# Subtracting the maxima from eight tiles at once, bucket bits on partitions, two padded value buffers

**Profile.** The page is one execution under the profiler, slowest core; times in us unless marked ns, Lnnn a source line. Parts: engine busy times, 40 slices in busy tenths (PEclk is TensorE's granted clock), DMA queues, the critical chain, the costliest instruction groups (busy, mean ns, idle before and its releaser), DMA issues. The chain is left out here.

```text
span 1506.2 us, 20294 instructions
## 1 busy us (share of the span) xinstructions
PE 1272.1 (84%) x5508; PEld 534.7 (36%) x5600; DVE 1251.3 (83%) x4043; ACT 1062.6 (71%) x1349; POOL 1297.8 (86%) x553
## 2 busy tenths in 40 slices
PE   3566898889888988989888988888899898888896
PEld 1112233343343434334343433434343343433343
DVE  4988999989797998979799798979989798988420
ACT  2254778778786877878687787868778786768741
POOL 1698989899898989999898998989898998999910
PEclk8577899999999999999999999999999999999999
DMA  5533343424434342443434244343524334342100
GB/s 144 161 119 116 110 142 110 137 84 126 119 107 134 110 137 85 124 123 105 134 111 139 81 124 122 106 134 110 147 83 135 114 96 140 112 123 73 56 8 7
DMA packets 89410, 167.53 MB, mean 111 GB/s; under 512 B 18128, under 2 KB 54224, under 8 KB 89296
## 3 DMA queue, kind: packets, MB, share of 16 engines
q1 hardware_dynamic: 89296, 166.23, 37.4%
HBM read 150.71 MB, written 15.47 MB: 110 GB/s over the span
## 5 line engine op out<-in xcount | busy, mean ns | idle before, releaser
L916 POOL TENSOR_TENSOR logits<-max_row,logits 128x2048 f32<-128x2048 f32 x256 | 1157.0, 4546 | 101.2 <-DMA max_row<-max_scratch 97.3
L741 DVE CUSTOM_DVE_ANT_0 logits<-s_bank,coeff 128x512 f32<-128x512 f32 x1024 | 695.7, 680 | 0.0
L955 ACT ACTIVATE logits<-logits 128x1024 f32<-128x1024 f32 x512 | 521.3, 1052 | 223.1 <-POOL logits L916 222.0
L706 DVE TENSOR_SCALAR coeff<-brow,bcol 128x516 bf16<-128x516 bf16 x1024 | 484.6, 473 | 137.8 <-PE s_bank L519 116.3
L519 PE MATMUL s_bank<-mov_stack,stat_stack 128*128 128x512 bf16 x932 | 313.8, 395 | 67.4 <-DVE rowmax L741 53.5
L539 PE MATMUL aux_bank<-logits,v_pad 128*32 128x512 f32 x2048 | 277.3, 664 | 80.7 <-ACT logits L955 72.2
L654 PE MATMUL f_bank<-hid_b,h_sb 128*128 128x512 f32 x512 | 244.3, 599 | 5.9 <-ACT hid_b L1036 5.0
L644 PE MATMUL f_bank<-hid_a,h_sb 128*128 128x512 f32 x512 | 244.5, 598 | 1.7 <-DVE hid_a L837 1.7
L519 PEld LDWEIGHTS s_bank<-mov_stack,stat_stack 128*128 128x128 bf16 x1024 | 98.1, 99 | 387.5 <-DVE rowmax L741 212.6
L539 PEld LDWEIGHTS aux_bank<-logits,v_pad 128*32 128x32 f32 x2048 | 61.5, 117 | 205.9 <-issue 205.9
L644 PEld LDWEIGHTS f_bank<-hid_a,h_sb 128*128 128x128 f32 x512 | 93.5, 190 | 96.5 <-issue 80.8
(11 more groups left out here) (93 smaller groups left out, 965.8 us busy)
## 6 DMA issues: line engine op xcount, KB each, us to landing
max_row<-max_scratch SPq DMA_DIRECT2D x128, 512.0 KB, 3.7
brow<-bucket_scratch SPq DMA_DIRECT2D x64, 522.0 KB
mov_stack<-q_scratch SPq DMA_DIRECT2D x192, 96.0 KB
stat_stack<-q_scratch SPq DMA_DIRECT2D x192, 96.0 KB
max_scratch<-rowmax_T SPq DMA_DIRECT2D x512, 1.0 KB
q_scratch<-q_parts SPq DMA_DIRECT2D x16, 384.0 KB, 4.6
x_in<-in_x SPq DMA_DIRECT2D x16, 256.0 KB, 4.3
q_scratch<-q_parts SPq DMA_DIRECT2D x16, 256.0 KB, 5.1
```

The source lines that it names most:

```text
L706: nc.vector.tensor_scalar(coeff[:, k % 3, :].rearrange("p (r n) -> p r n", r=ROW_RUNS), brow[:, h // 4 % 2, h % 4, :, 0:RUN], bcol[:, b % ...
L741: nc.vector.tensor_tensor_reduce(out=logits[:, ring(b, k), :], in0=tile_bank(k)[:], in1=coeff[:, k % 3, 0:SEQ], scale=float(E) ** -0.5, sc ...
L916: nc.gpsimd.tensor_tensor(tiles, max_row[:, m % 2, n, :].unsqueeze(1).broadcast_to([P, ST, SEQ]), tiles, ALU.subtract).then_inc(below_max_ ...
L955: nc.scalar.activation(logits[:, first:first + 2, :], logits[:, first:first + 2, :], ACT.Exp, scale=-1.0).then_inc(probs_done, 1)
```

**Old kernel.**

| | before |
|---|---|
| median of 3 runs | 1505.57 us |
| the profiled execution's own time | 1508.44 us |
| its span in the trace | 1506.2 us |
| GpSimd (POOL) busy | 1297.8 us, 86% |
| TensorE (PE) busy | 1272.1 us, 84% |
| VectorE (DVE) busy | 1251.3 us, 83% |
| ScalarE (ACT) busy | 1062.6 us, 71% |
| DMA engines busy | 37.4% of 16 |

**Reference program.**

```python
q = (x @ Wq.T + bq).reshape(B, S, H, Dh)          # x is the normalised input; B 16, S 512, H 16, Dh 8
v = (x @ Wv.T + bv).reshape(B, S, H, Dh)
qa = jnp.concatenate([q, jnp.ones((B, S, H, 1), q.dtype)], axis=-1)
proj = jnp.einsum('bshe,en->bshn', qa, hyperplanes)        # 6 hyperplanes
bits = (proj >= 0).astype(jnp.int32)
buckets = jnp.einsum('bshn,n->bsh', bits, 2 ** jnp.arange(NH, dtype=jnp.int32))
...
scores = jnp.einsum('bhsd,bhtd->bhst', q, q) / jnp.sqrt(jnp.float32(E))
same = (b_hs[:, :, :, None] == b_hs[:, :, None, :]).astype(scores.dtype)
coeff = NB - 2 + same                                      # 62, or 63 in the same bucket
attn = jax.nn.softmax(scores * coeff, axis=-1)
out = jnp.einsum('bhst,bhtd->bhsd', attn, v)
...
x = x + _layernorm(attention(_layernorm(x)))
x = x + _layernorm(ffn(_layernorm(x)))   # ffn: silu(x w1) * (x w2), two gelu layers 512x512, w3
```

**Change tried.** GpSimd subtracts a whole group (eight tiles) in one operation, and the ring has 48 tiles, so a group never crosses its end. The copy of the negated mean and of the variance plus epsilon goes from GpSimd to ScalarE. The hyperplane projection is one matmul with (hyperplane, head) on 96 partitions; VectorE adds the bias and compares in one operation, and two small matmuls with powers of two give the bucket as a column and as a row. VectorE adds the bias of the values straight into one of two padded buffers; ScalarE's copy into a single one is dropped. Many slots move, those of the transfers among them. The scratch for dynamic transfers is set to 4096 bytes.

```diff
-X_RSTD_SLOT = 46
-X_NORM_SLOT = 50
+X_PREPARE_SLOT = 43
+X_RSTD_SLOT = 48
+X_NORM_SLOT = 49
...
-SUB_LAG = 13
-EXP_LAG = 18
+SUB_SLOT = 10
+EXP_SLOTS = (12, 14, 14, 15)
-RING = 44
+RING = 48
...
-LOAD_SLOT = 4
-Q_STORE_SLOT = 9
-FIRST_XNT_SLOT = 2
-FIRST_Q_STORE_SLOT = 14
-X_LOAD_SLOT = 3
+LOAD_SLOT = 3
+Q_STORE_SLOT = 22
+FIRST_XNT_SLOT = 17
+FIRST_Q_STORE_SLOT = 34
+X_LOAD_SLOT = 30
+STACK_SLOT = 5
...
-                    sp.wait_ge(below_max_done, GROUP * (b * GROUPS + m - 1))
+                    sp.wait_ge(below_max_done, b * GROUPS + m - 1)
...
-                    if attend and k % QT == 0 and k // QT + 1 < QUADS:
+                    if attend and k % QT == STACK_SLOT and k // QT + 1 < QUADS:
                         quad = k // QT + 1
...
-                    if project and k == (QUADS - 1) * QT:
+                    if project and k == (QUADS - 1) * QT + STACK_SLOT:
...
-                        pe.wait_ge(v_pad_done, b + 1)
+                        pe.wait_ge(v_added, b + 1)
...
+                    nc.tensor.matmul(projection_bank(p, 0)[0:NH * H, :], hyper_sb[:], qT[:], start=True,
+                                     stop=True).then_inc(proj_psum, 1)
+                if k == BCOL_SLOT:
+                    pe.wait_ge(weights_made, 1)
+                    pe.wait_ge(bits_done, p + 1)
+                    for t in range(ST):
+                        last = nc.tensor.matmul(projection_bank(p, 0)[:, t * H:(t + 1) * H], bitsT[:, t * P:(t + 1) * P],
+                                                weights16[:], start=True, stop=True)
+                    last.then_inc(bcol_psum, 1)
...
-                    for t in range(ST):
-
-                        last = nc.tensor.matmul(projection_bank(p, 2)[0:H, t * P:(t + 1) * P], bcol16[:, t, :], ident16[:],
-                                                start=True, stop=True)
-                    last.then_inc(brow_psum, 1)
+                    nc.tensor.matmul(projection_bank(p, 2)[0:H, :], weights16[:], bitsT[:], start=True,
+                                     stop=True).then_inc(brow_psum, 1)
...
+                    nc.vector.tensor_tensor(v_pad[:, p % 2, :, :, 0:DH],
+                                            projection_bank(p, 1)[:].rearrange("p (t h d) -> p t h d", t=ST, d=DH),
+                                            bv_sb[:].rearrange("p (h d) -> p h d", d=DH).unsqueeze(1).broadcast_to([P, ST, H, DH]),
+                                            ALU.add).then_inc(v_added, 1)
...
+                    nc.vector.tensor_scalar(bitsT[:], projection_bank(p, 0)[0:NH * H, :], hbias_sb[:], 0.0, ALU.add,
+                                            ALU.is_ge).then_inc(bits_done, 1)
...
-                nc.gpsimd.tensor_scalar(shift[:], mv[:, :, 0], -1.0, 0.0, ALU.mult, ALU.add).then_inc(var_done, 1)
-                nc.gpsimd.tensor_scalar(var[:], mv[:, :, 1], EPS, 1.0, ALU.add, ALU.mult).then_inc(var_done, 1)
-                pool.wait_ge(var_done, 2 * n)
+                pool.wait_ge(prepared, n)
                 nc.gpsimd.tensor_tensor(out_[:], var[:], minus_half[:], ALU.pow).then_inc(done, 1)
...
-            def subtract(b, h):
-
-                m, n = divmod(h, GROUP)
-                if n == 0:
-                    pool.wait_ge(maxima_loaded[m % 2], 16 * (b * GROUPS // 2 + m // 2 + 1))
-                pool.wait_ge(logits_done, b * TILES + (h + 1) * ST)
-                tiles = logits[:, ring(b, h * ST):ring(b, h * ST) + ST, :]
-                nc.gpsimd.tensor_tensor(tiles, max_row[:, m % 2, n, :].unsqueeze(1).broadcast_to([P, ST, SEQ]), tiles,
+            def subtract(b, m):
+
+                pool.wait_ge(maxima_loaded[m % 2], 16 * (b * GROUPS // 2 + m // 2 + 1))
+                pool.wait_ge(logits_done, b * TILES + (m + 1) * GT)
+                first = ring(b, m * GT)
+                tiles = logits[:, first:first + GT, :].rearrange("p (h t) n -> p h t n", h=GROUP)
+                nc.gpsimd.tensor_tensor(tiles, max_row[:, m % 2].unsqueeze(2).broadcast_to([P, GROUP, ST, SEQ]), tiles,
                                         ALU.subtract).then_inc(below_max_done, 1)
...
-            def exponential(b, h, pair):
-
-                act.wait_ge(below_max_done, b * H + h + 1)
-                first = ring(b, h * ST) + 2 * pair
+            def exponential(b, m, n):
+
+                act.wait_ge(below_max_done, b * GROUPS + m + 1)
+                first = ring(b, m * GT) + 2 * n
                 nc.scalar.activation(logits[:, first:first + 2, :], logits[:, first:first + 2, :],
                                      ACT.Exp, scale=-1.0).then_inc(probs_done, 1)
+
+            def prepare(mv, var, shift, ready, done, n):
+
+                act.wait_ge(ready, n)
+                nc.scalar.activation(var[:], mv[:, :, 1], ACT.Identity, bias=eps[:])
+                nc.scalar.activation(shift[:], mv[:, :, 0], ACT.Identity, scale=-1.0).then_inc(done, 1)
...
-                        act.wait_ge(v_pad_clear, 2)
-                        nc.scalar.copy(v_pad[:, :, :, 0:DH], v_next[:]).then_inc(v_pad_done, 1)
...
-    nc = bacc.Bacc("TRN2", target_bir_lowering=False, num_devices=1)
+    nc = bacc.Bacc("TRN2", target_bir_lowering=False, num_devices=1, dynamic_dma_scratch_size=4096)
```

More of the change, by code:

```diff
@@ L52 @@
 EPS = 1e-5
[L55 to L63, removed]
+GATE_SLOTS = (43, 46, 49, 50)
+UP_SLOTS = (47, 48, 51, 52)
+FIRST_HIDDEN_SLOTS = (55, 57, 58, 59, 61, 61, 63, 64, 66, 66, 70, 71, 73, 73, 73, 75)
+SECOND_HIDDEN_SLOTS = (80, 80, 81, 82, 82, 82, 86, 87, 90, 91, 91, 91, 94, 97, 97, 98)
+SILU_SLOTS = (43, 48)
+MULTIPLY_SLOTS = (45, 47, 51, 52)
+OUTPUT_SLOTS = (102, 102, 103, 105)
+FIRST_GELU_SLOTS = (63, 70)
+SECOND_GELU_SLOTS = (86, 97)
 F_BANKS = 3
@@ L70 @@
 OUTPUT_BANK = 2
-PV_LAGS = (36, 36, 37, 37)
+PV_LAGS = (36, 36, 36, 37)
 COPY_LAG = 35
@@ L76 @@
 DIVIDE_LAGS = (38, 39)
-X_STATS_SLOT = 32
-X_MOMENTS_SLOT = 33
-X_RSTD_SLOT = 46
-X_NORM_SLOT = 50
-XNT_COPY_SLOT = 53
+X_STATS_SLOT = 35
+X_MOMENTS_SLOT = 41
+X_PREPARE_SLOT = 43
+X_RSTD_SLOT = 48
+X_NORM_SLOT = 49
+XNT_COPY_SLOT = 54
 XNT_SLOT = 59
-Q_COPY_SLOT = 55
+Q_COPY_SLOT = 59
 Q_SLOT = 60
-Q_HIGH_SLOT = 55
-V_SLOT = 30
+Q_HIGH_SLOT = 57
+V_SLOT = 32
 V_ADD_SLOT = 32
 Q_REST_SLOT = 61
-PROJ_SLOT = 27
-PROJ_ADD_SLOT = 28
-BITS_SLOT = 28
+PROJ_SLOT = 24
+BITS_SLOT = 26
 Q_MIDDLE_SLOT = 59
[L97 to L107, removed]
+BCOL_SLOT = 28
+BCOL_COPY_SLOT = 28
+Q_LOW_SLOT = 62
+ROW_SLOT = 42
+ROW_COPY_SLOT = 37
+ATT_STATS_SLOT = 23
+ATT_MOMENTS_SLOT = 24
+ATT_PREPARE_SLOT = 24
+ATT_RSTD_SLOT = 29
+ATT_NORM_SLOT = 29
 RESIDUAL_SLOT = 32
-Y1_STATS_SLOT = 35
-Y1_MOMENTS_SLOT = 36
+Y1_STATS_SLOT = 32
+Y1_MOMENTS_SLOT = 34
+Y1_PREPARE_SLOT = 33
 Y1_RSTD_SLOT = 36
[L112 to L118, removed]
+Y1_NORM_SLOT = 36
+YNT_SLOT = 42
+YNT_COPY_SLOT = 37
+FFN_SLOT = 41
+END_STATS_SLOT = 43
+END_MOMENTS_SLOT = 48
+END_PREPARE_SLOT = 50
 END_RSTD_SLOT = 52
 END_NORM_SLOT = 56
-Y2_SLOT = 57
-SUB_LAG = 13
-EXP_LAG = 18
+Y2_SLOT = 59
+SUB_SLOT = 10
+EXP_SLOTS = (12, 14, 14, 15)
 S_BANKS = 4
-RING = 44
+RING = 48
 GROUP = 2
@@ L129 @@
 STORE_SLOT = 2
[L130 to L134 removed]
+LOAD_SLOT = 3
[3 more added lines that the diff above has]
+X_LOAD_SLOT = 30
 ROW_STORE_SLOT = 42
[L136 to L137 removed]
+STACK_SLOT = 5
+X_RES_SLOT = 45
+OUT_SLOT = 62
 def sandwich_kernel(nc, x, wqT, bq, wvT, bv, hyper_blocks, hyper_bias, w1T, w2T, h1T, h2T, scales, w3T, w3_s, out):
@@ L163, in sandwich_kernel @@
         hyper_sb = sb("hyper_sb", [P, NH * H])
-        hbias_sb = sb("hbias_sb", [P, NH, H])
-        pow2_sb = sb("pow2_sb", [P, NH, H])
+        hbias_sb = sb("hbias_sb", [NH * H, 1])
+        weights_sb = sb("weights_sb", [NH * H, H])
+        weights16 = sb("weights16", [NH * H, H], BF16)
         w1_sb = sb("w1_sb", [P, HID])
@@ L202, in sandwich_kernel @@
         max_row = sb("max_row", [P, 2, GROUP, SEQ])
-        v_pad = sb("v_pad", [P, ST, H, VW])
+        v_pad = sb("v_pad", [P, 2, ST, H, VW])
         oT = sb("oT", [P, SEQ])
@@ L206, in sandwich_kernel @@
         spare = sb("spare", [P, 1])
+        eps = sb("eps", [P, 1])
         table_warm = sb("table_warm", [P, 1])
@@ L251, in sandwich_kernel @@
         v_psum = sem("v_psum")
-        v_next_done = sem("v_next_done")
+        v_added = sem("v_added")
         proj_psum = sem("proj_psum")
-        proj_done = sem("proj_done")
+        weights_built = sem("weights_built")
+        weights_made = sem("weights_made")
         bits_done = sem("bits_done")
         bcol_done = sem("bcol_done")
-        bcol16_done = sem("bcol16_done")
+        bcol_psum = sem("bcol_psum")
         brow_psum = sem("brow_psum")
@@ L328, in groups_at @@
                 return [(i, m - 1)]
[L329 to L339, removed]
+            if step == 0 and m < 1 and feed:
+                return [(i - 1, GROUPS - 1 + m)]
             return []
@@ L581, in project_step @@
                         pe.wait_ge(att_done, (p - 1) * QUADS)
-                    for t in range(ST):
```

(104 more changed lines are left out.)

28 lines of the change are left out of this document (6 added, 22 removed).

**Estimate beforehand.** The prediction took GpSimd to bound the steady part: 35 us from small operations plus 25 us from subtractions made 60, less 16 for waits on TensorE, 44 us. It forecast 1462 us, range 1438 to 1494.

**After the run.** New time over old: 0.9456, so faster.

The kernel after takes 1426.38 us (median of 4 runs, 1424.55 to 1430.66) beside 1508.24 us of the kernel before on the same chip: a ratio of 0.9456, 95% interval 0.9401 to 0.9511, 82 us less. The direction held; the gain is nearly twice the 44 us forecast.

What follows compares the result with a forecast made beforehand.

Steps and rivals of the forecast that it cites:

- the 44 us forecast: Whole kernel: predicted gain, 60 us of work removed from GpSimd's path less 16 us, giving 1462 us.
- GpSimd bounds the steady part: Steady part: claimed the chain of waits is almost unbroken GpSimd work, 83.62 us a batch, about 73 of it subtractions.
- GpSimd waited 59.5 us for maxima: GpSimd before subtractions: a wait of 59.5 us read from the profile, given no term in the sum.
- the part that the prediction counted as a risk: Next heads' stacks asked for five slots later: could bring the time near 1540 us; slower overall given 0.08.
- The stacks' later slot: Stacks load behind the maxima's load: each of 64 quads might start 1.5 us later, 96 us, time near 1540 us.
- VectorE's 97.4 us before its coefficients: VectorE before coeff: 97.4 us of waits, listed under PE, read as waits for a free ring place.
- The two operations before each power: GpSimd before each power: removing two small operations saves 0.55 us, four times a batch, 35 us in 16 batches.
- The halved number of subtractions: GpSimd subtractions: one fixed part of 0.195 us less in each of 128 pairs, 25 us.
- the coarser hand-over: Exponentials wait for eight tiles instead of four: first about 4.5 us later, counted as even against four more ring tiles.
- the longer ring: Ring: four more tiles of about 1.3 us, counted as even against exponentials waiting for eight tiles.
- the 60 us of work taken from GpSimd: GpSimd's path: 35 us from small operations before powers plus 25 us from half of the subtractions.
- the deduction: About a quarter, 16 us, taken off the 60 us because part of the gain should end in waits on TensorE.

**Why the prediction was right in its direction and too small.**

The main cause of the measured gain is the order of the transfers, above all one constant. The "stacks" are the queries of the next four heads as TensorE takes them, with their bucket rows. Before, their loads, about 1.1 MB, were issued ahead of the maxima's store of every second group of eight tiles; after, they come behind the maxima's load. With that slot alone moved in the kernel before, it took 1458.0 us beside 1510.0; with two more transfers moved (the maxima's load from slot 4 to 3 and the query's store from 9 to 22), 1437.0 beside 1505.8; and with that slot alone put back in the kernel after, 1540.4 us. The kernel after takes 1426.4.

The mechanism is in the traces. The maxima make a round trip through memory before GpSimd can subtract them. For the groups that had the stacks ahead of them, the time from the maxima being ready to the issue of their load was 7.2 us before and is 2.3 us after: about 2 us of it was SyncE at the stacks' issues, about 3 us the store landing late behind their data. The Trainium skill ("DMA: Bandwidth & Descriptors", section "Queues, rings and completion order") says that on each DMA engine the descriptors of one issuing queue are consumed in ring order, though a later one may finish its write first; by that a 1 KB store does not start before the megabyte ahead of it has, and the traces agree: 5.0 to 5.7 us from store to load behind the stacks, 2.2 to 2.6 without. That the order in the queue does this, and not the sharing of the DMA engines by itself, was not tested apart. GpSimd, the busiest engine, stood 58.5 us in twelve batches waiting for maxima before, 12.5 after, and 0.4 with the transfers alone moved.

Point by point:

- "GpSimd bounds the steady part" was right, though with gaps in it. Once the transfers alone were moved it was busy 971.4 of 987.7 us. Before it was busy 971.2 of 1049.5. The prediction read an almost unbroken row off one batch of 83.62 us near the end; the twelve batches in the middle took 87.46 us on average, 4.9 of them waits for maxima.
- The step that failed is the treatment of those gaps. The prediction noted that GpSimd waited 59.5 us for maxima, and then gave it no term. It counted only work taken away, and so left out the largest effect of the change, 69 us when the transfers alone were moved: the wait then fell from 58.5 to 0.4 us in twelve batches.
- That the time fell as forecast is owed to the part that the prediction counted as a risk, not to the work that it counted. With four transfers at their old slots and all the rest of the change in place the kernel took 1530.2 us beside 1505.8: the work taken from GpSimd did not make it faster there.
- The stacks' later slot was named as the strongest way to a slower kernel, at 64 x 1.5 = 96 us and 1540 us in all. The sign was wrong: issuing them at slot 0 is what costs. VectorE did not starve for stacks: in twelve batches of the kernel after TensorE, which makes its scores, waited for their data once, 1.0 us. By coincidence the number came out nearly right for the opposite case: the kernel after with the stacks at slot 0 takes 1540.4 us.
- VectorE's 97.4 us before its coefficients were read as waits for a free ring place. The profile had said TensorE, and it meant it. In the kernel before (start, length, what; in brackets the wait ahead of it):

```profile
652.07 0.09 DVE L741 DVE_READ_ACCUMULATOR2_ANT rowmax<- 128x1 f32 x1
654.57 3.19 PE L539 MATMUL aux_bank<-logits,v_pad 128*32 128x512 f32 x16 [4.33 <-ACT logits L955]
657.70 0.61 PE L519 MATMUL s_bank<-mov_stack,stat_stack 128*128 128x512 bf16 x1
...
658.34 0.48 DVE L706 TENSOR_SCALAR coeff<-brow,bcol 128x516 bf16<-128x516 bf16 x1 [6.19 <-PE s_bank L519]
```

  TensorE stands at the values' matmuls until exponentials come that wait for GpSimd, and in its program the next scores are behind them. So a stall of GpSimd for late maxima, 5.17 us long and ending at 643 us, comes back at 652 us as one of 6.19 us on VectorE: a stall travels round the loop. With the transfers alone moved, and every operation and the ring of 44 as before, these waits fell from 97.7 to 36.1 us in twelve batches (first the kernel before, then that run; us, times, longest):

```profile
DVE coeff L706 <- PE s_bank L519: 97.7, 37, 6.5
DVE coeff L707 <- PE s_bank L520: 36.1, 47, 1.1
```

  In the kernel after they are 23.1 us. A ring of 44 against one of 48 places was not tried by itself; in the program TensorE stands at the values of a quad from 36 tiles after the quad's first, before either ring is full, so no effect of it beyond making groups of eight possible is expected, but that is not shown.
- The two operations before each power were sized at 35 us; put back into the kernel after they cost 24. The direction and the mechanism were right, the size was nearly half too large.
- The halved number of subtractions was sized at 25 us, from 0.195 us fixed. The trace gives 2 x 4546 - 8916 = 176 ns, 22 us, and back to back even less (9.03 us for two, 8.89 for one, 0.14). Split again, with the finer hand-over, the kernel takes 1428.0 us: worth nothing that can be measured. The prediction had booked the coarser hand-over as even against the longer ring. In the runs GpSimd's 13 us less work in twelve batches came with 9 us more waiting for maxima, and ScalarE waited 23.0 us for subtractions that it did not wait for with the finer hand-over; which of the two gives the saving back was not separated.
- So the 60 us of work taken from GpSimd, 44 after the deduction, were worth far less in place: from 1437.0 with the transfers alone to 1426.4 with everything is 11 us. That is less than the 24 us of the two small operations by themselves; what the rest of the change gives back, or whether the parts simply do not add, stays open. The other engines are now nearly as busy: in the twelve batches VectorE is busy 94%, TensorE 92% and GpSimd 96%, and GpSimd waits 21.8 us for ScalarE ahead of the residual. Which of them now ends last most often was not separated.
- And with the stacks ahead of the maxima, the rest of the change is a loss: 1530 and 1540 us against 1506 and 1510. The wait for maxima was 87.5 and 99.3 us in twelve batches, against 58.5 with subtractions of four tiles. That the eight-tile hand-over is what makes a late row of maxima dearer is a guess from this and was not tried alone; the engines' slots moved too.

**What to carry to other kernels.**

When the busiest engine has waits in its row, price them before its work: find what the awaited transfer was queued behind, since a few KB on the critical path issued behind a megabyte that nobody needs yet cost more here than all the arithmetic that was moved. Issue the small urgent transfer first, then the bulk; one slot constant was worth 52 us in one kernel and 114 us in the other. And read a wait where the profile puts it, following in-order engines backwards, before supposing a full buffer.

**What the runs showed of the hardware that was not expected.**

- A store of four times 1 KB takes 2.2 to 2.6 us from its issue to the issue of the load that waits for it in seven of a batch's eight groups in the kernel after, and 5.0 to 5.7 us with 1.1 MB issued ahead on the same queue, at a mean DMA share of only 40%. The average load did not show this delay.
- The order has a small price on the other side: the load of maxima (512 KB written) lands 4.5 to 5.0 us after its issue in every second group of the kernel after, where the stacks are issued right behind it, and 3.7 to 4.2 us in the others.
- One GpSimd subtraction over 4096 elements a partition takes 8.92 us, two over 2048 take 9.09 by their sum and 9.03 back to back, so a big operation saves 0.1 to 0.2 us for each that it replaces.
- TensorE's matmuls on the values took 664 ns each on average before and 613 after for the same shape and count (2048), without a change to them. The difference is the granted clock: at full clock (the level of 2.4 GHz) they took 597 and 598 ns, at half (1.2 GHz) 1058 and 1059. In twelve batches of the kernel before the clock fell to the lower level twelve times, each time near a stand of TensorE of 3.0 to 4.5 us at the values' matmuls; in those of the kernel after it did not fall at all. One of these stretches, behind the 4.33 us for which TensorE stood at the values' matmuls (start and end, length, busy us of TensorE, its weight loads, VectorE, ScalarE and GpSimd, then the mean clock, 0.58, the DMA share and GB/s):

```profile
654.50:658.30 3.80, 3.73 (x21) 0.80 (x25) 0.00 (x0) 1.06 (x1) 3.80 (x2) 0.58 0.34 138
```

  So a stall elsewhere also made TensorE's own work slower for a while: it was busy 929.0 us in twelve batches before and 909.2 with the transfers alone moved, which left its work as it was. The mean clock was 0.97 and 1.00. How much of the waits this adds was not separated. The kernel after with the stacks at slot 0 shows 0.97 again.
